# Gated cross-attention and FFN on one core: the row means of rows 3 to 7 turned through DRAM, and their statistics placed ahead of the first FFN step

### Which function is being tuned?

```python
# x, ctx: (8, 256, 1024) float32
def _layernorm(x):
    m = mean(x, -1); v = var(x, -1)
    return (x - m) / sqrt(v + 1e-5)

sim = softmax(ctx @ _layernorm(x).T * 256 ** -0.5, axis=1)   # einsum ncs,nds->ncd, softmax over c
# (the key's rows c are normalised over, for each query d)
att = einsum('ncd,nds->ncs', sim, ctx)
x = x + tanh(g_xattn) * att
# FFN: inputs and hidden rounded to fp8 values, weights fp8 values, INNER = 2752
h = silu(fp8(_layernorm(x)) @ gate.T) * (fp8(_layernorm(x)) @ up.T)
x = x + tanh(g_ffn) * (fp8(h) @ down.T)
```

### What does the change do?

For rows 3 to 7 the means no longer go through TensorE. GpSimd's queue writes the 256 means of a row from `mv` to a DRAM tensor (`mean_rows`, four bytes each), and when this has landed reads them back, broadcast to all 128 partitions, into `means`. `centre` reads `means` there instead of the PSUM bank. The statistics of both tiles stand ahead of the first FFN step of the pass instead of in steps 0 and 1. The wait for the bank's earlier reader, which stood in `transpose_means`, stands in `scores`. GpSimd's loop over the rows is written out. Row 2 (the pass b = 1) stays as it was.

```diff
--- before.py
+++ after.py
@@ -108,6 +108,8 @@
         den = sb("den", [P, TT], f32)
         rden = sb("rden", [P, TT], f32)
 
+        mean_rows = nc.dram_tensor("mean_rows", (BATCH, SEQ), f32, kind="Internal").ap()
+
         ps_gate = [ps("ps_gate0"), ps("ps_gate1")]
         ps_up = [ps("ps_up0"), ps("ps_up1")]
         ps_down = [ps("ps_down0"), ps("ps_down1")]
@@ -138,6 +140,8 @@
         s_rstd = sem("rstd_ready")
         s_copied = sem("means_copied")
         s_mean = sem("means_transposed")
+        s_mean_out = sem("means_in_dram")
+        s_mean_in = sem("means_loaded")
         s_turned = sem("row0_context_transposed")
         s_ctxt_row0 = [sem(f"row0_ctxT_written{h}") for h in range(2)]
         s_xturned = sem("row0_x_transposed")
@@ -176,6 +180,9 @@
 
         def opening(a):
             return isinstance(a, int) and a < 2
+
+        def second(b):
+            return 1 if isinstance(b, int) and b == 1 else 0
 
         def group(a):
             return 1 if isinstance(a, int) and a == 1 else 0
@@ -361,9 +368,21 @@
                 pool.dma_start(w_down[t * DTAIL:(t + 1) * DTAIL, KI - 1, :], down_tail).then_inc(s_wd[last_piece], 16)
             for t in range(TT):
                 inverse_root(3 * TT + t, t, 1)
-            with pool.Fori(2, BATCH) as a:
-                for n in range(2 * TT):
-                    inverse_root(2 * TT * a + n, n % TT, 0)
+
+            def turn_means(a):
+                pool.dma_start(mean_rows[a, :].rearrange("(t p) -> p t", p=P), mv[0][:, :, 0],
+                               allow_slow_non_contiguous=True).then_inc(s_mean_out, 16)
+                pool.wait_ge(s_mean_out, 16 * (a - 2))
+                pool.dma_start(means[:, :, :].rearrange("p t n -> p (t n)"),
+                               mean_rows[a:a + 1, :].to_broadcast([P, SEQ])).then_inc(s_mean_in, 16)
+
+            for a in range(2, BATCH):
+                for t in range(TT):
+                    inverse_root(2 * TT * a + t, t, 0)
+                if a > 2:
+                    turn_means(a)
+                for t in range(TT):
+                    inverse_root(2 * TT * a + TT + t, t, 0)
 
         @block.scalar
         def _(act):
@@ -528,6 +547,8 @@
 
             def scores(a):
                 landed = s_ctxt_row1 if group(a) else s_ctxt
+                if not opening(a):
+                    pe.wait_ge(s_out, NG * (a - 1))
                 for t in range(TT):
                     for k in range(KD):
                         if t == 0 and k % 4 == 0:
@@ -713,7 +734,7 @@
                 for p in range(PAIRS):
                     wide_product(b, p, 0)
                     if following:
-                        if p == 3:
+                        if p == 3 and second(b):
                             transpose_means(a)
                         if p == 4:
                             scores(a)
@@ -809,8 +830,9 @@
                 need(row_at["sums", t])
                 need(aggregate(a, t))
                 variance(a, t)
-                dve.tensor_scalar(means[:, t, :], ident[:, :], 0.0, mv[group(a)][:, t:t + 1, 0], ALU.mult, ALU.add)\
-                    .then_inc(s_copied, 1)
+                if a <= 2:
+                    dve.tensor_scalar(means[:, t, :], ident[:, :], 0.0, mv[group(a)][:, t:t + 1, 0], ALU.mult, ALU.add)\
+                        .then_inc(s_copied, 1)
 
             def ln1_stats(a, t, i):
                 ln1_sums(a, t, i)
@@ -822,7 +844,8 @@
                 return mark(dve.tensor_scalar(srstd[group(a)][:, :], rstd[group(a)][:, :], SCORE_SCALE, None, ALU.mult))
 
             def mean_of(a, t):
-                return mean_bank(a)[:, t * P:(t + 1) * P].rearrange("p (o n) -> p o n", o=1).to_broadcast([P, 4, P])
+                mean = means[:, t, :] if a > 2 else mean_bank(a)[:, t * P:(t + 1) * P]
+                return mean.rearrange("p (o n) -> p o n", o=1).to_broadcast([P, 4, P])
 
             def centre_row0(t):
                 dve.wait_ge(s_mean_row0, t + 1)
@@ -838,7 +861,10 @@
                 at = xT_row1 if group(a) else xT
 
                 if t == 0:
-                    dve.wait_ge(s_mean, a)
+                    if a > 2:
+                        dve.wait_ge(s_mean_in, 16 * (a - 2))
+                    else:
+                        dve.wait_ge(s_mean, a)
                     if group(a):
                         dve.wait_ge(s_xt_row1, 16)
                     else:
@@ -1047,6 +1073,9 @@
                     residual1(1, 1, 1)
                 for p in range(PAIRS):
                     if attends:
+                        if p == 0 and not second(b):
+                            for t in range(TT):
+                                ln1_stats(a, t, n)
                         if p == 4:
                             for t in range(TT):
                                 maxima(a, t)
@@ -1072,7 +1101,7 @@
                         if p in (5, 6):
                             norm2(1, p - 5)
                     if attends:
-                        if p in (0, 1):
+                        if second(b) and p in (0, 1):
                             ln1_stats(a, p, n)
                         if p in (2, 3):
                             centre(a, p - 2)
```

### Where does the old version spend its time?

One profiled execution on the slowest core, in us unless ns is written; L12 is line 12 of the kernel. 1 busy time (PEld: TensorE's weight loads), 2 busy tenths in 40 slices (PEclk: granted clock), 3 DMA queues, 4 the chain that ended last, 5 costly groups with the idle time before them and its releaser, 6 DMA issues.

```text
span 585.4 us, 8020 instructions
## 1 busy us (share of the span) xinstructions
PE 576.1 (98%) x2950; PEld 310.5 (53%) x2950; DVE 479.6 (82%) x1056; ACT 176.3 (30%) x227; POOL 45.8 (8%) x77
## 2 busy tenths in 40 slices
PE   8999998999999999999999999999999999999998
PEld 7658863464544645455454644446454464544454
DVE  5998995778997789796897979977899778996862
ACT  2273344221431324213431224303153121431110
POOL 2444100100001000010000100000000100000000
PEclk9999999999999999999999999999999999999999
DMA  8999998873146332553227333263333600141112
GB/s 303 272 213 215 213 213 173 338 186 97 36 89 219 98 90 44 123 176 99 90 45 189 108 90 99 54 179 101 97 98 60 173 18 18 36 113 59 37 36 73
DMA packets 78763, 72.70 MB, mean 124 GB/s; under 512 B 65168, under 2 KB 65424, under 8 KB 77840
## 3 DMA queue, kind: packets, MB, share of 16 engines
q1 hardware_dynamic: 73824, 55.33, 33.9%
q0 software_dynamic: 4912, 17.04, 14.6%
HBM read 65.54 MB, written 8.39 MB: 126 GB/s over the span
## 4 chain that ended last, share of the span: by engine, by line
PE 87%; DMA 9%; DVE 2%; issue 1%; POOL 1%; another core or an unknown queue 0%; SPq 0%; ACT 0%
PE ps_gate L625 21%; PE ps_up L625 21%; PE ps_down L632 11%; PE ps_misc L632 11%; PE ps_misc L511 10%; DMA w_down<-down_main 8%; PE ps_misc L543 7%; PE ps_up L600 1%; PE ps_gate L605 1%; DMA ctx_sb<-ctx 1%; PE ps_gate L600 1%; DVE w_down L968 1%; PE ps_down L641 1%; POOL w_down L359 1%; PE ps_up L543 1%
## 5 line engine op out<-in xcount | busy, mean ns | idle before, releaser
L625 PE MATMUL ps_gate<-w_gate,qT 128*128 128x512 bf16 x560 | 132.3, 379 | 0.0
L625 PE MATMUL ps_up<-w_up,qT 128*128 128x512 bf16 x560 | 132.3, 379 | 0.0
L412 ACT ACTIVATE act_sb<-ps_gate,fac 128x512 f32<-128x512 f32 x80 | 54.8, 686 | 251.4 <-DVE hmag L957 132.0
L625 PEld LDWEIGHTS ps_gate<-w_gate,qT 128*128 128x128 bf16 x560 | 54.7, 98 | 68.3 <-issue 3.8
L900 DVE SCALAR_TENSOR_TENSOR act_sb<-ps_up,fac,act_sb 128x512 f32<-128x512 f32 x80 | 59.9, 749 | 37.1 <-PE ps_up L625 32.0
L625 PEld LDWEIGHTS ps_up<-w_up,qT 128*128 128x128 bf16 x560 | 54.8, 98 | 66.2 <-issue 3.4
L632 PE MATMUL ps_down<-w_down,hq 128*128 128x512 bf16 x336 | 77.1, 379 | 2.5 <-DMA w_down<-down_main 2.3
L632 PE MATMUL ps_misc<-w_down,hq 128*128 128x512 bf16 x315 | 72.6, 379 | 0.0
L939 DVE SCALAR_TENSOR_TENSOR act_sb<-hmag,act_sb 128x512 f32<-128x512 bf16 (+1 forms) x88 | 59.5, 676 | 0.8
L331 POOL TENSOR_TENSOR rstd<-veps,nhalf 128x1 f32<-128x1 f32 x32 | 25.8, 807 | 434.9 <-DVE veps L799 434.9
L632 PEld LDWEIGHTS ps_down<-w_down,hq 128*128 128x128 bf16 x336 | 32.4, 98 | 40.6 <-issue 4.6
(11 more groups left out here) (128 smaller groups left out, 535.5 us busy)
## 6 DMA issues: line engine op xcount, KB each, us to landing
x_row<-x SPq DMA_DIRECT2D x16, 512.0 KB, 4.2
out<-x_row SPq DMA_DIRECT2D x14, 512.0 KB, 7.2
xT<-x_t SPq DMA_DIRECT2D x6, 1024.0 KB, 6.7
ctxT<-ctx_t SPq DMA_DIRECT2D x12, 512.0 KB, 4.7
ctx_sb<-ctx SPq DMA_DIRECT2D x6, 1024.0 KB, 5.0
w_gate<-gate_main POOLq DMA_DIRECT2D x10, 512.0 KB, 21.5
w_up<-up_main POOLq DMA_DIRECT2D x10, 512.0 KB, 24.1
w_down<-down_main POOLq DMA_DIRECT2D x10, 512.0 KB, 41.9
```

What stands on the lines that cost most here:

```text
L412: act.activation(act_sb[:, p % 2, :], ps_gate[p % 2][:, :], ACT.Silu, scale=fac[:, 2:3]).then_inc(s_silu, 1)
L625: m = pe.matmul(bank[p % 2][:, :].rearrange("p (a n) -> p a n", a=2), qT[:, w, k, t * P:(t + 1) * P], wt[:, 2 * n:2 * n + 2, k, :], start= ...
```

### How long did it take before?

| | |
|---|---|
| median of three, us | 585.4 |
| profiled execution: its own time, us | 587.2 |
| profiled execution: span, us | 585.4 |
| TensorE matmul busy | 576.1 us, 98% |
| VectorE busy | 479.6 us, 82% |
| ScalarE busy | 176.3 us, 30% |
| GpSimd busy | 45.8 us, 8% |
| granted TensorE clock | 0.999 |
| x_row<-x, 512 KB, issue to landing | 4.2 us |
| out<-x_row, 512 KB, issue to landing | 7.2 us |
| xT<-x_t, 1024 KB, issue to landing | 6.7 us |

### What was predicted before the run?

TensorE, busy 98% of the span, was taken to bound the kernel. 585.4 - 1.1 (transposes) - 1.2 (wait for centring) = 583.1 us; with part of the second term kept back, 583.5 us, between 582.3 and 588.0.

### Did it help?

The kernel now needs 5.7% more time.

| | before | after |
|---|---|---|
| median time, us | 585.68 (4 runs, 585.29 to 586.35) | 618.97 (4 runs, 617.91 to 620.86) |
| ratio, 95% interval | | 1.0568 [1.0552, 1.0584] |
| profiled execution: its own time / span, us | 587.2 / 585.4 | 618.14 / 616.3 |
| TensorE busy, us | 576.1 | 585.1 |
| mean granted clock | 0.999 | 0.981 |

The change makes the kernel slower by 5.7%. From the page of the kernel after: the line of TensorE's busy time, its busy share and granted clock in 40 slices, the chain that ended last by engine and by line, and the landing times of two kinds of transfer.

What follows compares the result with a forecast made beforehand.

Steps and rivals of the forecast that it cites:

- Two transposes leave TensorE's stream: Between gate and up product in five passes: without the means' two transposes TensorE saves 0.21 us each, 1.1 us in all.
- Earlier statistics and fewer copies: VectorE, ahead of centring: earlier statistics and two copies fewer free most of TensorE's wait before the scores, 5 x 0.25 = 1.2 us.
- The first hidden block starts 0.5 us late: VectorE behind the early statistics: first hidden block some 0.5 us late, unseen by TensorE; later blocks over 1 us earlier.
- Two small transfers at 2.5 to 3.5 us each: GpSimd's queue: write and read back bring the means at about 397 to 398; centring wants them near 399; it just fits.
- The way to the other side: Four-byte transfers beside stores and x loads take 5 us each; centring 2 us late per pass, 593 us; slower: chance 0.20.

### Why was the prediction wrong?

The kernel was forecast at 583.5 us, slightly faster. It measured 618.97 against 585.68, 5.7% slower. **The main cause is the time the 256 single four-byte elements take to land in DRAM: 9.1 us in the median, in a place where 9.9 us were to be had for the write and the read back together.** (The write is issued 4.78 us into a pass; the scores could start at 15.54, and follow 0.82 us behind the start of centring: 15.54 - 0.82 - 4.78.) With that write put as two pieces of 512 bytes (of the identity tile instead of the means) and the same queue, place and waits, it landed in 3.1 us and the kernel took 584.72 us, ratio 0.9968 [0.9954, 0.9982] to the kernel before. With the slow transfers left in place but neither centring nor TensorE waiting for them it took 585.32. Which part of the form counts, the number of pieces, their size or the 128 partitions they come from, wasn't tried.

- *Two transposes leave TensorE's stream, 0.21 us a pass, 1.1 in all.* Right: a pass takes 70.15 us with them and 69.93 without, 0.22 us.
- *Earlier statistics and fewer copies free VectorE and end TensorE's short wait for centring, 1.2 us.* Right in kind, too large: the early statistics alone gave 0.12 us a pass, 0.6 in all (kernel with that alone: 585.17 against 586.58, ratio 0.998 [0.9969, 0.9991]), and leaving out the copies as well gave no more. With the two-piece write the two gains together are 1.7 us over the passes and 1.9 us in the time (584.72 against 586.58), which is what the forecast of 583.5 had kept of them.
- *The first hidden block starts 0.5 us late and TensorE doesn't see it; the later blocks start over 1 us earlier.* Right: 0.4 us late, no gap; with the two-piece write the second block starts 0.4 us earlier and the next two 1.4 us.
- *Two small transfers at 2.5 to 3.5 us each bring the means at 397 to 398, 11 to 12 us into the pass; it just fits.* This is the step that failed, and the term of the sum that was put at zero. I priced a small transfer by its bytes, from loads of 512 KB that land in 4.2 us. The write took 8.8 to 10.8 us, the read back 3.4 to 6.3, and centring started 17.3 to 20.7 us into the pass. With the write in pieces of 512 bytes the two took 3.1 and 3.2 us, within my estimate: the estimate was good for a contiguous transfer and wrong for this one.
- *The way to the other side: five microseconds each, behind the stores of the row before, 593 us.* It named the right wait and gave it too small a size, and for the write a wrong reason: with the stores held back until the write had landed, it still took 8.8 to 9.5 us, in the slowest pass nearly 8 of them with no packet in the trace on any queue. For the read back, 4.9 us, it was near in size, and right to look at the traffic beside it, as shown below.

By the Trainium skill, "DMA: Bandwidth & Descriptors", Rules for kernel authors, a strided last dimension becomes one descriptor per element. The two forms of the write, 9.1 and 3.1 us for the same 1 KB, agree with its advice to make the last dimension contiguous; the count of descriptors itself no run here shows. The packets that the trace records for the element write are 16 of 64 bytes, the whole 1 KB, and 16 of 4 bytes.

The 32.8 us that the five passes grew by divide as follows, measured from the passes with the two-piece write (five times 69.93 us, 349.6 us):

| | us |
|---|---|
| scores start later: 101.6 in sum, against 5 x 15.54 | 23.9 |
| slower behind that at full clock, waiting for the second tile's centring: 5 x (55.36 - 54.39) | 4.9 |
| the clock at 0.50 behind the idle time, in four of the passes: 282.5 - 5 x 55.36 | 5.7 |
| less the gain of the change, 351.3 - 349.6 | -1.7 |

55.36 us is what the stretch took where the clock stayed full although the scores were late (55.37 in the pass over row 6 itself, 55.36 or 55.37 in four passes with TensorE kept busy by unused matmuls). In each of these five passes TensorE waits 0.61 us a second time, for the second tile's centring. Between the two centrings VectorE works a hidden block, and they start 3.8 us apart, early or late; TensorE's scores of the second tile start 4.3 us behind the first's, where they start 3.45 us behind with the two-piece write. That this makes up most of the 0.98 us is read from the trace, not tested.

Part of the delay came in a second step. The store that is issued 0.98 us into a pass landed in 12.5 to 14.4 us instead of 6.6 to 7.0 as soon as the element write stood beside it, also where nobody waited for the means. In the changed kernel it landed 0.2 to 0.45 us ahead of that write in every pass. The second load of x waits for this store, and so moved from about 11 us into the pass to between 13.5 and 15.4, close to the read back, which took 4.9 us instead of 3.2. In the last changed pass, which has no loads of x, the read back took 3.35 us; in the four with loads 4.8 to 6.3. Summed over the five passes the write took 31.4 us more than the two-piece write, and the read back 8.4 us more; of these 39.8 us, 23.9 came out as later scores and the rest filled slack. What exactly holds the store, and where the write spends its time between its last packet and its landing, stays open.

With 16 unused matmuls in the gap to keep TensorE busy the time stayed at 619.68 us. In the profiled execution (617.69 us) the mean clock rose from 0.981 to 0.997, and the gain of 4.9 us behind the start of the scores was met by scores that started 4.4 us later, behind writes that landed later. So the clock's 5.7 us are a reading of the passes, and no kernel's time has shown them.

### What carries over to other kernels?

Price a small transfer by its form before its bytes: read how many separate pieces it has at either end, and don't take the landing time of a wide load for a scatter of single elements. A round trip that replaces 0.2 us of the bounding engine's work must fit into the slack of the stage with its slowest landing, since what it overruns is paid in full, and some more while the other engines catch up and the clock recovers. If such a trip is wanted, lay the values along one partition first, or have a form of write with long pieces; here that form had centring begin 2.0 us before its latest harmless start (2.8 ahead of the scores, less the 0.8 it needs), for a gain of about 0.3% (0.2 to 0.5).

### What did the runs show of the hardware?

- A write of 1 KB from SBUF to DRAM took 8.8 to 10.8 us as 256 elements of four bytes (up to 11.8 in the kernel with the unused matmuls) and 3.0 to 3.3 us as two pieces of 512 bytes, on the same queue at the same place. The two pieces landed 0.17 us behind a store in every pass, so their time alone may be shorter.
- The element write took as long with the stores held back (8.8 to 9.5 us) as beside them. In the pass of 9.5 us the trace has all its 32 packets, the whole 1 KB among them, within 1.6 us of the issue, and no packet on any queue in the last 7.9.
- It came with a later landing of a store of another queue: 512 KB landed in 12.5 to 14.4 us instead of 6.6 to 7.0. In the last changed pass the last large packet beside the write starts 7.2 us into the pass, against 7.1 with the two-piece write, and the store lands at 13.4 instead of 7.6.
- The read back of 128 KB took 3.35 us where no load of x stood beside it, 4.8 to 6.3 us where loads did, and 6.3 to 7.2 us with the held stores beside it.
- Behind 4.1 to 5.8 us of idle time TensorE's granted clock fell (0.50 where a whole window lay in it); behind 2.38 us it stayed at 1.00 in the pass over row 6. In the kernel with the unused matmuls it stayed at 1.00 behind 2.56 us and showed 0.72 over a window of 6 us behind 2.77. In one more execution of the changed kernel (its stores were to be held, by a wait that held nothing) it showed 0.66 over 5 us behind 3.00 and behind 3.17 us.
